# Attention on one core: order of the half-array products within a step, scores together and then maxima together

## The edit

In a step of TensorE's program, both heads' scores are now issued first, and the maxima products (their mask first, where the tile has one) behind them, the lower half first. Before, score and maxima products alternated, each score beside a maxima product on the other half, and the mask came ahead of the first score. The values products stay last. What is computed, and which waits belong to which product, stays.

```diff
             def step(u, z, s, before, after):
                 peaks = [(v, (z + rel) % 2, j) for v, rel, j in ST.peak_due(s, u, after)]
+                if 0 <= s < N:
+                    score_bank(u, z, s, 0)
+                    score_bank(u, z, s, 1)
                 for v, y, j in peaks:
                     peak_mask(v, y, j)
-                if 0 <= s < N:
-                    score_bank(u, z, s, 0)
-                for v, y, j in peaks:
-                    peak_bank(v, y, j, 1)
-                if 0 <= s < N:
-                    score_bank(u, z, s, 1)
-                for v, y, j in peaks:
-                    peak_bank(v, y, j, 0).then_inc(peak_ready, 1)
+                    peak_bank(v, y, j, 0)
+                    peak_bank(v, y, j, 1).then_inc(peak_ready, 1)
                 for v, rel, *what in ST.due("pv", s, u, before, after):
                     values_product(v, (z + rel) % 2, *what)
```

## What the kernel has to compute

```python
b, s, d = x.shape                       # 4, 2048, 256; H = 16 heads of HD = 16
q = (x @ W_q).reshape(b, s, H, HD).transpose(0, 2, 1, 3)
k = (x @ W_k).reshape(b, s, H, HD).transpose(0, 2, 1, 3)
v = (x @ W_v).reshape(b, s, H, HD).transpose(0, 2, 1, 3)
scores = jnp.einsum('bhqd,bhkd->bhqk', q, k)
causal = jnp.triu(jnp.ones((s, s), dtype=bool), k=1)
scores = jnp.where(causal, -jnp.inf, scores)
attn = jax.nn.softmax(scores / jnp.sqrt(jnp.float32(HD)), axis=-1)
ctx = jnp.einsum('bhqk,bhkd->bhqd', attn, v)
```

## The kernel as it stood

| what | before |
|---|---|
| median of 3 runs | 2933.91 us (2932.32 to 2933.98) |
| profiled execution: its own time, its span | 2946.18 us, 2944.4 us |
| TensorE busy (weight loads apart) | 2608.9 us, 89% |
| VectorE busy | 2187.8 us, 74% |
| ScalarE busy | 1712.3 us, 58% |
| first and last start of score products in the profile | 341.9 and 1916.7 us |

### Its profile

How to read it: one execution, slowest core, us unless ns; L and a number is a source line. 1 busy time by engine, 2 the same in 40 slices (tenths; PEclk the granted TensorE clock), 3 DMA queues, 4 the chain that set the end, 5 groups by cost and what they waited for, 6 DMA issues and landing times. The chain is left out here.

```text
span 2944.4 us, 56666 instructions
## 1 busy us (share of the span) xinstructions
PE 2608.9 (89%) x18392; PEld 1607.2 (55%) x18392; DVE 2187.8 (74%) x3086; ACT 1712.3 (58%) x3167; POOL 585.0 (20%) x1209
## 2 busy tenths in 40 slices
PE   3695799998998998998989999829999999999998
PEld 2584333333333333333333333229889988888887
DVE  5573998888887887887888889116766777777774
ACT  3442277777776776776767777714444444444443
POOL 0111111121111121112111211123443421111111
PEclk6897599899998999998999999959999999999999
DMA  5586202220232032212311220031111100000000
GB/s 97 191 289 175 48 14 56 56 56 11 60 56 52 15 60 57 41 25 57 60 29 38 56 60 13 9 101 60 54 60 64 44 1 15 15 15 22 14 15 22
DMA packets 116447, 160.71 MB, mean 55 GB/s; under 512 B 42123, under 2 KB 75662, under 8 KB 110030
## 3 DMA queue, kind: packets, MB, share of 16 engines
q1 hardware_dynamic: 102206, 152.20, 20.3%
q10 hardware_dynamic: 13968, 5.02, 0.9%
HBM read 94.14 MB, written 61.34 MB: 53 GB/s over the span
## 5 line engine op out<-in xcount | busy, mean ns | idle before, releaser
L997 ACT ACTIVATE prob<-p_score 128x512 f32<-128x512 f32 x2176 | 1142.1, 603 | 500.3 <-PE p_score L1021 497.4
L948 DVE TENSOR_REDUCE part_max<-p_peak 128x2 f32<-128x1024 f32 x896 | 1063.5, 1217 | 213.6 <-PE p_peak L1054 207.0
L1021 PE MATMUL p_score<-q_op,k_op 50*128 50x512 f32 (+3 forms) x2560 | 879.8, 428 | 90.3 <-ACT prob L997 38.5
L1054 PE MATMUL p_peak<-k_op,q_op 48*128 48x512 f32 (+3 forms) x2560 | 887.9, 445 | 13.0 <-DVE part_max L948 11.4
L1021 PEld LDWEIGHTS p_score<-q_op,k_op 50*128 50x128 f32 x2560 | 414.4, 192 | 622.6 <-ACT prob L997 436.0
L1076 PE MATMUL p_out<-prob,v_op 128*32 128x512 f32 (+3 forms) x5120 | 614.2, 563 | 25.8 <-ACT o_t L1003 25.8
L1054 PEld LDWEIGHTS p_peak<-k_op,q_op 48*128 48x128 f32 x2560 | 407.8, 195 | 28.9 <-DVE part_max L948 24.1
L1602 PE MATMUL d_y<-down_half,d_hidden 128*128 128x256 f32 x3072 | 383.4, 284 | 3.2 <-DVE d_hidden L1383 2.6
L1590 PE MATMUL d_h<-d_x_t,up_half 128*128 128x512 f32 x1536 | 370.9, 398 | 12.3 <-ACT d_gelu L1497 8.5
L1602 PEld LDWEIGHTS d_y<-down_half,d_hidden 128*128 128x128 f32 x3072 | 371.5, 190 | 6.4 <-DVE d_hidden L1383 5.4
L1590 PEld LDWEIGHTS d_h<-d_x_t,up_half 128*128 128x128 f32 x1536 | 285.9, 189 | 85.9 <-ACT d_gelu L1497 15.2
(11 more groups left out here) (124 smaller groups left out, 2152.7 us busy)
## 6 DMA issues: line engine op xcount, KB each, us to landing
q_op<-q_parts SPq DMA_DIRECT2D x96, 256.0 KB, 5.7
k_op<-k_parts SPq DMA_DIRECT2D x96, 256.0 KB, 5.8
q_parts<-a_parts SPq DMA_DIRECT2D x32, 512.0 KB, 3.6
k_parts<-a_parts SPq DMA_DIRECT2D x32, 512.0 KB, 5.2
ctx<-o_t SPq DMA_DIRECT2D x64, 256.0 KB, 2.3
a_x<-in_L_attn_a_x SPq DMA_DIRECT2D x16, 512.0 KB, 5.8
d_x_in<-in_L_attn_a_x SPq DMA_DIRECT2D x16, 512.0 KB, 3.7
d_num<-ctx SPq DMA_DIRECT2D x64, 128.0 KB
```

What stands on the lines that cost most here:

```text
L948: dve.tensor_reduce(part_max[:, g, 2 * p:2 * p + 2, at], tile, AX.X, ALU.max)\
L997: act.activation(prob[:, i % ST.PBUF, par, :], p_s[:, ST.place(z, s, par)], ACT.Exp, scale=SCALE)\
L1021: return pe.matmul(out[:, at:at + n], k_op[z][half(par, ROWS), p, kb * P:(kb + 1) * P], q_op[z][half(par, ROWS), p, q0:q0 + n], start=True ...
L1054: return pe.matmul(bank[:, at:at + n], q_op[y][half(par, PROD), p, q0:q0 + P], k_op[y][half(par, PROD), p, key:key + n], start=start, stop ...
```

## A guess before measuring

TensorE's in-order queue, with a score waiting for ScalarE, was taken to bound the attention phase; 544 pairs at 0.28 to 0.34 us gave 152 to 185 us, less some 45: about 125 us growth, predicted 3060 us, range 2985 to 3115.

## Measured

New time over old: 1.0343, so slower.

The changed kernel takes 3034.74 us (median of 4 runs, 3022.78 to 3042.99) against 2933.27 us: a ratio of 1.0343, 95% interval 1.0307 to 1.0379. That is slower by 101 us. The profiled execution took 3042.99 us, its span is 3041.3 us against 2944.4, 96.9 us more.

The account below looks back on a forecast made before the run.

Parts of the forecast that it names:

- The direction and the mechanism: TensorE's attention queue: slower, chance 0.90, as both maxima products of B stand behind the score waiting for ScalarE, not one.
- the late score itself: Second score of a pair's second step: ScalarE's start, and so the release it waits for, don't come earlier.
- The extra stage: Second maxima product behind the waiting score, needing the same half and running after it: 0.28 to 0.34 us per pair.
- The count of rounds: Attention phase: 544 pairs of steps, from 1088 steps, each charged the added time: 152 to 185 us in all.
- the exceptions: Pairs of steps not in the pattern: the last unit mostly without maxima, masked and short tiles waiting on other things.
- the deduction: Some 45 us taken off for pairs not in the pattern and for scores no longer behind the wait for VectorE.
- The credit for the freed wait on VectorE: Scores no longer stand behind a wait that ended 67.7 us of idle time; part of some 45 us taken off.
- strongest case for a faster kernel: Freed VectorE wait worth its whole 67.7 us, extra stage costing next to nothing: about 2870 us; faster given 0.06.

## Afterwards

### Why the prediction was right, and which terms were off

**The direction and the mechanism were right.** Two steps of TensorE's queue and the values products behind them make a round. The prediction said that the round's last score product waits until ScalarE frees a bank of the ring of three score banks, that TensorE's queue lets nothing past it, and that the changed order puts both maxima products of the step behind it instead of one. That is the main cause of the measured 101 us. With the maxima products put ahead of the two scores in the steps that end in values products, and all else ordered as in the changed kernel, the kernel took 2911.0 us, against 3034.7 for the changed one and 2931.5 for the one before, measured beside it. With the products in their old order, and only the wait for the bank moved ahead of both maxima products, the kernel took 3060.5 us, a few of them perhaps for the instruction that this adds. So what costs is which products stand behind the stalled one; that two scores, or two maxima products, run beside each other costs nothing.

**That the late score itself would not come earlier was right.** In the rounds without masks that ran at full clock it starts 1.26 us after the round's first score, before and after the change (medians). With exponentials cut to a quarter of their columns it came after 0.94 us: the release by ScalarE sets it.

**The extra stage was sized too high.** The prediction took 0.28 to 0.34 us, from the distance of the first two pairs of a round. Measured in the same rounds it is 0.23 us (values products 0.66 us behind the late score instead of 0.43), and over all distances of 2.4 to 3.45 us between values products 0.194 us on average (2.750 to 2.944). The first distance of a round is not the rate: in the changed kernel the first pairs are 0.34 us apart (1511.12 to 1511.46) and the next product follows 0.24 us later (1511.70). The kernel before shows it too, in a round whose paired products start at 512.00 and 512.27 us. That was the distance to take.

**The count of rounds was the term most in error.** All 544 pairs of steps were charged, and the exceptions only lumped into the deduction. Some 390 distances between values products are of the length of a round, 2.4 to 3.45 us, and 362 of them hold the score products of two steps with maxima products among them. The 390 grew by 390 x 0.194 = 76 us, where the prediction's product was 152 to 185; the shorter and longer distances grew by only 17 us together, part of that the clock. Masked tiles, which the prediction named among the exceptions, follow the pattern too: the 137 rounds with mask products grew by 0.256 us on average, more than the 0.170 us of those without.

**The credit for the freed wait on VectorE was wrong.** The change let scores go ahead of a wait for VectorE that had ended 67.7 us of idle time, and for that and for the rounds not in the pattern some 45 us were taken off together. With mask products and wait put back ahead of the scores the changed kernel took 3032.5 us instead of 3034.7, no difference, although 121 us of idle time ahead of weight loads were then put down to VectorE. Rounds without masks stayed at 2.90 us. Idle time that one releaser ended is worth nothing where another wait would end at the same time. The prediction's strongest case for a faster kernel, at 2870 us, rested on this credit in full, and on an extra stage that costs next to nothing, which cost 0.23 us a round.

**The sum.** The forecast growth of 125 us stood against 101. Rounds and stage were both too high, and a deduction for which the runs show no gain covered most of it. That the time, 3034.7 us against 3060, came nearer than the terms is luck. About 10 us of the profiled growth is not the mechanism but the clock: behind the last maxima product, in an order that didn't change, the same work took 76.5 us instead of 66.5, at a granted clock of 0.69 instead of 0.87.

### What to carry to other kernels

In an engine that issues in order, find the one instruction of each round that has to wait for another engine, and count what stands behind it up to the round's next stage; work that has no wait of its own belongs ahead of it. Here that alone was worth 4%: the same products, in the same pairs, took 3034.7 us with the maxima products behind the waiting score and 2911.0 us with them ahead of it. For the size, take the distance of products in the middle of a stream, not the first one, and count the rounds that have the pattern by their starts in the timeline, not from the number of steps.

### What the runs showed of the hardware that was not expected

Two products on the two halves of the array run beside each other whichever pair it is: two scores (at 1511.12 us in the changed kernel, two products recorded within 0.50 us), two maxima products, or one of each. When the wait stands last, the round without masks is the same to a hundredth of a microsecond: at full clock a median of 2.685 us with the maxima products ahead of both scores, and of 2.691 us in the kernel before, with its mixed pairs.

The granted clock is not the same in every execution. With the maxima products ahead of both scores it was 0.98 to 0.99 from 600 to 1500 us, in the kernel before 0.95 to 0.97 (one profiled execution each). That the order makes this difference is not shown: over whole executions the clock is 0.945 to 0.952 in six of the one and 0.932 to 0.949 in nine of the other, and the ranges overlap. In the kernel before, one fall to the lower level of 1.2 GHz comes with a wait of TensorE for the transfer of the shifts:

```profile
931.68 0.79 PE L1021 MATMUL p_score<-q_op,k_op 50*128 50x512 f32 x1 [2.65 <-DMA q_op<-shift_turned]
```

Score products then last 0.79 us instead of 0.50, and the window of 930 to 941.4 us has a granted clock of 0.52. Executions of one kernel differ with the clock as well: the changed kernel took 3022.78 us at a mean clock of 0.946 and 3042.99 at 0.938, and the kernel before, in nine executions beside the experiments, from 2926.39 us at 0.947 to 2960.07 at 0.932. A difference of some 10 us between two single executions of these kernels says little.
